# The end of a first image pair: two feed-forward chunks in whole batches, and the next pair's centring products in twos between them

## The edit

The up products of chunks 5 and 6 are issued as a whole chunk of eight, as those of chunks 2 to 4 are, and no longer as two halves with a centring product for each two up products. The centring products come in the groups (0, 1), (2, 3), (4, 5) and (6) between the batches of up and down products. ScalarE does the squares of a chunk's groups after all eight gelus of that chunk, and VectorE does the output of chunk 4 between the sums of groups 1 and 2 and that of chunk 5 after the sum of group 6. The banks of the sixteen up products change with it: both chunks now use 7, 1, 2, 3, 4, 7, 1, 2.

```diff
-    return banks if final else banks + [4, 1, 2, 3, 4, 1, 2, 3] + [4, 1, 2, 3, 4, 7, 2, 3]
+    return banks if final else banks + 2 * [7, 1, 2, 3, 4, 7, 1, 2]
...
+NEXT_GROUPS = {LN1_FROM: ((0, 1), (), (), (2, 3)), LN1_FROM + 1: ((4, 5), (6,), (), ())}
+NEXT_FIRST = {LN1_FROM: 2, LN1_FROM + 1: 3}
+
+
+def next_groups(c):
+
+    return [g for part in NEXT_GROUPS[c] for g in part]
...
                 for c in range(whole_chunks(final)[-1] + 1, NCH):
-                    for half in range(2):
-                        us = (2 * half, 2 * half + 1)
-                        for u in us:
-                            up(c, (2 * u, 2 * u + 1))
-                        if half == 0 and c + 1 < NCH:
-                            u_transposes(c + 1)
-                        if (c, half) == (LN1_FROM, 0) and not final:
-                            pe.wait_ge(ln3_out, groups_done + NT // 4)
-                        for u in us:
-                            if (c - LN1_FROM) * UC + u in range(NT // 4) and not final:
-                                ln1_product(pe, x1, (c - LN1_FROM) * UC + u)
-                        if c >= 2:
-                            for u in us:
-                                down(c - 1, u)
+                    up(c, range(2 * UC))
+                    if c + 1 < NCH:
+                        u_transposes(c + 1)
+                    first, second, _, last = NEXT_GROUPS[c]
+                    for g in first:
+                        ln1_product(pe, x1, g)
+                    for u in (0, 1):
+                        down(c - 1, u)
+                    for g in second:
+                        ln1_product(pe, x1, g)
+                    for u in (2, 3):
+                        down(c - 1, u)
+                    for g in last:
+                        ln1_product(pe, x1, g)
...
-                        g = (c - LN1_FROM) * UC + (j - 3) // 2
-                        if not final and j % 2 == 1 and 0 <= g < NT // 4:
+                    if not final and c >= LN1_FROM:
+                        for g in next_groups(c):
                             ln1_square(act, g)
...
-                    if not final:
-                        for u in range(UC):
-                            if c >= LN1_FROM and u == UC - 1:
-                                output(c - 1)
-                            if (c - LN1_FROM) * UC + u in range(NT // 4):
-                                ln1_squares_sum(dve, (c - LN1_FROM) * UC + u)
+                    if not final and c >= LN1_FROM:
+                        for g in next_groups(c)[:NEXT_FIRST[c]]:
+                            ln1_squares_sum(dve, g)
+                        output(c - 1)
+                        for g in next_groups(c)[NEXT_FIRST[c]:]:
+                            ln1_squares_sum(dve, g)
```

## What the kernel has to compute

```python
x = conv3x3_depthwise(x, kernel) + x               # (32, 56, 56, 64)
x = x + afno(_ln(x, n1_g, n1_b), ...)              # 2-D FFT over the image, per-block MLP, inverse FFT
x = _ln(x, n2_g, n2_b)
x = x + galerkin(x, ...)                           # k, v normalized per head; kv = k^T v / N; q kv; wo
x = _ln(x, n3_g, n3_b)
h = gelu(x @ w_up.T + b_up)                        # 64 -> 512
x = x + h @ w_down.T + b_down                      # 512 -> 64
```

## Baseline

| | |
|---|---|
| time, median of 3 runs | 358.87 us (357.98 to 358.94) |
| the profiled execution's own time | 360.08 us |
| its span on the slowest core | 357.7 us (the cores: 354.3 to 357.7) |
| TensorE products, busy | 330.7 us, 92% of the span |
| VectorE, ScalarE, GpSimd, busy | 239.7, 220.3 and 105.8 us |
| chain that ended last, by engine | TensorE 77%, VectorE 12%, ScalarE 5% |

### Profiler output for the unedited kernel

The page is one execution under the profiler, slowest core; times in us unless marked ns, Lnnn a source line. Parts: engine busy times, 40 slices in busy tenths (PEclk is TensorE's granted clock), DMA queues, the critical chain, the costliest instruction groups (busy, mean ns, idle before and its releaser), DMA issues.

```text
span 357.7 us, 6958 instructions; the slowest of 8 cores (354.3 to 357.7 us)
## 1 busy us (share of the span) xinstructions
PE 330.7 (92%) x2702; PEld 211.9 (59%) x2702; DVE 239.7 (67%) x442; ACT 220.3 (62%) x451; POOL 105.8 (30%) x120
## 2 busy tenths in 40 slices
PE   0999989999979998999989999999997998999994
PEld 0579953378648884434544894349755887344431
DVE  4978577865898959988545548876598877812111
ACT  1189457861589847836365547873378957775660
POOL 2235993279016701333300001330003650110000
PEclk9999999999999999989999999999998999999999
DMA  7841061000000000001010035000000000000111
GB/s 171 267 143 42 11 149 31 0 2 2 2 0 3 2 0 2 0 0 79 0 51 3 27 84 132 0 2 2 2 0 0 4 0 2 0 0 22 57 51 53
DMA packets 4895, 12.48 MB, mean 35 GB/s; under 512 B 896, under 2 KB 3712, under 8 KB 4608
## 3 DMA queue, kind: packets, MB, share of 16 engines
q1 hardware_dynamic: 4864, 12.04, 11.8%
HBM read 5.50 MB, written 3.21 MB: 24 GB/s over the span
## 4 chain that ended last, share of the span: by engine, by line
PE 77%; DVE 12%; ACT 5%; issue 2%; DMA 2%; SPq 0%; DVEq 0%
PE ps L1153 11%; PE ps L1139 11%; PE ps L960 7%; PE ps L973 7%; PE ps L1051 5%; PE ps L1067 4%; PE ps L939 4%; PE ps L540 3%; PE ps L1018 3%; PE ps L1030 3%; PE ps L1058 2%; DMA xin<-in_x_dram 2%; PE ps L1040 2%; DVE tk L1489 2%; PE ps L992 2%
## 5 line engine op out<-in xcount | busy, mean ns | idle before, releaser
L1349 ACT ACTIVATE big<-ps,up_b 128x448 f32<-128x448 f32 x112 | 61.1, 648 | 38.2 <-PE ps L1139 38.1
L1139 PE MATMUL ps<-u_sb,up_w 64*128 64x448 f32 x224 | 50.0, 559 | 2.5 <-ACT u_sb L1329 2.1
L1153 PE MATMUL ps<-big,kept_w 128*64 128x448 f32 x224 | 47.5, 563 | 0.0
L1664 POOL TENSOR_SCALAR ostage<-u_sb,second_w,y_b 128x448 f32<-128x448 f32 x14 | 18.8, 1343 | 82.4 <-DVE u_sb L1561 58.6
L1139 PEld LDWEIGHTS ps<-u_sb,up_w 64*128 64x128 f32 x224 | 21.1, 186 | 29.0 <-issue 18.6
L1223 ACT ACTIVATE big<-ps,kept_w 128x392 f32<-128x392 f32 (+1 forms) x64 | 33.1, 602 | 7.0 <-PE ps L960 7.0
L1392 DVE TENSOR_SCALAR big<-ps,kept_w 128x392 f32<-128x392 f32 (+1 forms) x64 | 36.2, 631 | 0.1
L1637 POOL TENSOR_TENSOR sx<-sx,sq 128x392 f32<-128x392 f32 (+1 forms) x14 | 14.6, 1042 | 72.7 <-DVE sq L1403 72.7
L468 DVE SCALAR_TENSOR_TENSOR x<-xin,first_w,x 128x440 f32<-128x440 f32 (+8 forms) x21 | 30.1, 1432 | 0.5
L960 PE MATMUL ps<-parts,l_w 32*128 32x392 f32 (+1 forms) x256 | 29.0, 532 | 1.2 <-DVE big L1392 1.1
L1051 PE MATMUL ps<-kv_w,flat 128*112 128x256 f32 x112 | 29.3, 388 | 0.0
(11 more groups left out here) (159 smaller groups left out, 629.3 us busy)
## 6 DMA issues: line engine op xcount, KB each, us to landing
parts<-parts SPq DMA_DIRECT2D x24, 98.0 KB, 2.2
xin<-in_x_dram SPq DMA_DIRECT2D x1, 1568.0 KB, 9.3
big<-in_prep_dram SPq DMA_DIRECT2D x1, 1345.0 KB, 13.3
out_dram<-ostage SPq DMA_DIRECT2D x2, 672.0 KB, 3.0
xin<-in_x_dram SPq DMA_DIRECT2D x1, 896.0 KB, 7.1
parts<-parts SPq DMA_DIRECT2D x8, 112.0 KB, 2.3
out_dram<-ostage SPq DMA_DIRECT2D x2, 448.0 KB, 2.4
out_dram<-ostage SPq DMA_DIRECT2D x4, 224.0 KB, 2.5
```

Source lines behind the costliest of these rows:

```text
L1139: pe.matmul(bank(banks[job], CH), up_w[rows, u * P:(u + 1) * P], u_sb[rows, c % U_SLOTS, :], start=True, stop=True).then_inc(up_mm, 1)
L1153: mm = pe.matmul(ps[b * C:(b + 1) * C, down_banks[c], 0:CH], wt["w_down"][:, u * C:(u + 1) * C], m_hid[:, c % 2, 2 * u + b, :], start=(u = ...
L1349: act.activation(m_hid[:, c % 2, j, :], bank(banks[job], CH), ACT.Gelu, bias=up_b[:, j // 2:j // 2 + 1]).then_inc(gelu_out, 1)
L1664: pool.tensor_scalar(ostage[:, c * CH:(c + 1) * CH], u_sb[:, c % U_SLOTS, :], col["n3_g"], y_b[:, :], ALU.mult, ALU.add).then_inc(res_out, 1)
```

## Timing with the edit

The edit saved 0.7% of the run time.

| | before | changed |
|---|---|---|
| time, median of 6 runs each | 358.90 us (357.98 to 359.60) | 356.51 us (355.36 to 356.91) |
| ratio, 95% interval | | 0.993 (0.9902 to 0.9958) |
| span of the cores in the profiled execution | 354.3 to 357.7 us | 350.8 to 354.4 us |
| first up product of chunk 5 to first row transform ("the stage") | 25.51 us | 23.52 us |

The kernel became 2.4 us faster. The stage can be read off the timeline of each core, and it is nearly the same on all eight: 25.50 to 25.52 us before, 23.51 to 23.53 us after. So 1.99 us of the gain lie there. What comes behind it did not change: on cores whose mean granted clock was 1.000, first row transform to the end of the span is 354.4 - 195.93 = 158.47 us before (core 4), and 350.9 - 192.60 = 158.30, 350.8 - 192.52 = 158.28 and 352.8 - 194.26 = 158.54 us after (cores 1, 4 and 6).

The account below looks back on a forecast made before the run. TensorE was taken to bound the end of the first pair and what follows; 1.45 + 0.65 + about 0.3 = 2.4 us saved gave 356.5 us, range 355.4 to 358.2.

Parts of the forecast that it names:

- The waits of the two centring products: End of first pair: products 3 and 5 lose their 0.65 and 0.80 us waits for VectorE's copies, 1.45 us saved.
- Centring products issued in twos and no longer singly: Products 2 to 5 on TensorE: 4.5 us as singles, 3.8 us as two pairs, 0.65 us saved.
- Whole batches that save a little at their seams: TensorE's whole batches in the stretch were to save a little at their seams; no separate size given.
- The wait before the row transforms: Final 0.62 us wait before the next pair's row transforms: some of it was to stay; about 0.3 us closes the sum.
- the closing chain: Named as the limit: after chunk 6's gelus, last sums end at 192.7 against 195.71, first row transform at 194.5.
- TensorE's own work: In the stretch before the row transforms, estimated to end at 194.5 to 195, against first transform at 194.5.
- The way to a slower kernel: Chunk 6's first up product waits for chunk 4's output, squares 2 and 3 precede its gelus: 360.5 us; slower 0.07.

## Looking back

### Why the prediction was right in its total, and wrong in three of its terms

The time was forecast at 356.5 us and measured at 356.51 us. The direction and the place were right: TensorE's waits at the end of the first pair. That the total agrees so closely is luck: the sum of 2.4 us was put together from terms that did not all hold, the stage (from the first up product of chunk 5 to the first row transform) gave 1.99 us, and the interval of the ratio, 0.9902 to 0.9958, leaves anything from 1.5 to 3.5 us.

**Main cause.** The kernel became faster because of the order of the squares on ScalarE. In the kernel before, a square stood behind gelus whose up products TensorE issued only after the next down products; VectorE's copy, which empties the bank, came after the square, and the centring product that wanted the bank waited: 0.65 us once and 0.80 us once. These are the gelus (line 1349), the squares (862) and the copies (868) of the kernel before that products 3 and 5 waited for:

```profile
178.70 1.16 ACT L1349 ACTIVATE big<-ps,up_b 128x448 f32<-128x448 f32 x2 [2.88 <-PE ps L1139]
179.75 0.60 ACT L862 ACTIVATE sq<-ps 112x512 f32<-112x512 f32 x1
180.38 0.69 DVE L868 COPY c<-ps 112x512 f32<-112x512 f32 x1 [3.24 <-ACT sq L862]
...
184.96 1.16 ACT L1349 ACTIVATE big<-ps,up_b 128x448 f32<-128x448 f32 x2 [3.07 <-PE ps L1139]
186.00 0.60 ACT L862 ACTIVATE sq<-ps 112x512 f32<-112x512 f32 x1
186.64 0.69 DVE L868 COPY c<-ps 112x512 f32<-112x512 f32 x1 [2.05 <-ACT sq L862]
```

ScalarE stood idle for 2.88 and 3.07 us in front of those gelus, while the squares behind them had their input from 176.06 and 182.26 us on, where products 1 and 3 end. The copies end at 181.07 and 187.33 us, and the two products start at 181.13 and 187.47 us.

With that order alone changed, and TensorE's program left as it was, the kernel took 356.56 us, against 359.47 us for the kernel before in runs beside it (ratio 0.9913, interval 0.9865 to 0.9961), and the stage fell from 25.51 to 23.11 us. With the batches and twos alone, and the squares at their old places, it took 358.06 us (ratio 0.9961, interval 0.9908 to 1.0014), and the stage fell to 24.99 us. The full change is at 23.52 us. So the order of the squares takes 2.40 us from the stage where TensorE works in half batches and 1.47 us where it works in whole ones; the whole batches take 0.52 us from it with the old order and add 0.41 us with the new one.

**The waits of the two centring products, 1.45 us: right in size, half right in cause.** Both waits are gone. The prediction saw the square that stood behind gelus, but then gave the credit to the pairs with a batch between them, in which the copies have time to finish. Batches between gain only 0.52 us while the squares stand among the gelus: with the squares at their old places both waits were gone too, but ScalarE was idle for 1.99 us in front of a square whose product was not there yet, the down products waited 0.91 us for a bank that a later gelu empties, and the up batch behind took 4.36 us. The Trainium skill, "TensorE: Matmul & The Clock Gate", section "Architectural detail: the array is 16× 32×32, not 1× 128×128", calls ScalarE and VectorE strictly first in, first out; the trace agrees, as in that run gelu 4 starts behind the square, at 176.93 us, though the eight up products were done by 174.99 us.

**Centring products issued in twos and no longer singly, 0.65 us: a mis-sized term, and not the work of the twos.** The forecast took 4.5 us for four singles and 3.8 us for two pairs from the rows' durations, which overlap at their ends. Cut from start to start and without their waits, the products 2 to 5 took 2.84 (2 and 3) + 2.95 (4 and 5) - 1.45 = 4.34 us, and in pairs 2 x 1.93 = 3.86 us: 0.48 us. And the twos were not needed for it. Products 2 and 3, and 4 and 5, stood next to each other in the program before; only the wait cut them into singles. With the squares moved alone they ran as pairs of 2.00 us by the rows as well.

**Whole batches that save a little at their seams: wrong for the up products.** Down products gained 0.84 us, of which 0.62 is the wait that ended and 0.22 the seams. But the 16 up products lost 0.79 us. With the banks 7, 1, 2, 3, 4, 7, 1, 2 the last three of eight wait for gelus 0, 1 and 2 of their own batch, and a batch takes 3.87 us where chunk 4's, in which only one bank comes back so soon, takes 3.42 us. With six banks in chunk 6 (1, 2, 3, 4, 7, 0, 1, 2) its batch took 3.34 us and the stage 22.99 us, 0.53 us less and 0.12 us less than with half batches and the squares moved; so there it was the banks, and not the whole batch as such, that lost time. The prediction had looked at the first product in bank 7, which did not wait, and not at the reuse within a batch.

**The wait before the row transforms, about 0.3 us: it was 0.62 us, all of it.** In the closing chain (the last squares, copies and sums) the last sum ended 21.63 us behind the stage's start, 0.9 us later than the 20.7 estimated. TensorE's own work, estimated to end 22.5 to 23.0 us behind the start, took the whole 23.52 us; it ended last, as the prediction had thought it might.

So 1.45 + 0.48 + 0.62 + 0.22 - 0.79 = 1.98 us, against 1.99 us in the stage. The forecast left out a cost of 0.79 us, set the gain of the twos too large and those of the last wait and the seams too small; the rest of the 2.4 us between the medians is not resolved by the traces.

**The way to a slower kernel,** priced at 360.5 us, did not come about. It had chunk 6's first up product wait for the output of chunk 4, with squares 2 and 3 ahead of the gelus, and both come 3 us late; 3 us on the forecast would be 359.5 us, and the prediction gives no sum for 360.5. In the changed kernel the output ended at 181.28 us and the product started at 182.47, right behind the centring products; the first gelu of chunk 6 waited 0.41 us for its product and none for the squares.

**What stays open:** whether half batches with the moved squares are faster than the whole change. Their stage is 0.41 us shorter, but 356.56 and 356.51 us, taken beside 359.47 and 358.90 us of the kernel before, are the same time within what was measured. Six banks for both chunks were not tried, and six banks in chunk 6 were run once (356.74 us), so that their 0.53 us is shown in the stage and not in the time.

### What to carry to other kernels

Where one engine mixes two chains in one program order, look for the operation that stands behind inputs which come later than its own: the wait that it causes shows two engines further, at whoever wants the buffer, and moving three such squares ahead cost TensorE nothing here. Before giving the gain to a reordering of the bottleneck engine, try the other engine's order alone; here it held the whole gain in the stage, and the larger rewrite gave 0.4 us of it back through its banks. When a batch is made longer, count after how many products each bank comes back, and compare with the consumer's pace.

### What the runs showed that was not expected

TensorE's busy time hid a wait. In the changed kernel it is busy for 23.52 of the 23.52 us of the stage, with 138 instructions; with other banks for one chunk the same 138 take 22.99 us, and that too is shown as busy throughout:

```profile
172.14:195.13 22.99, 22.99 (x138) 13.08 (x136) 12.43 (x21) 14.09 (x25) 1.29 (x2) 1.00 0.08 29
```

In the changed kernel the wait shows only in TensorE's weight loads (PEld), as 0.23 us "ACT big" before two pairs of loads. What differs is how the last up products go in step. In chunk 4's batch of 3.42 us the weight loads of the last products stand in one row of four (166.59, behind one wait of 0.52 us); in the slow batch they stand in two rows of two, 0.52 us apart:

```profile
166.59 0.37 PEld L1149 LDWEIGHTS ps<-u_sb,up_w 64*128 64x128 f32 x4 [0.52 <-ACT big L1359]
...
173.63 0.29 PEld L1149 LDWEIGHTS ps<-u_sb,up_w 64*128 64x128 f32 x2 [0.23 <-ACT big L1359]
174.15 0.29 PEld L1149 LDWEIGHTS ps<-u_sb,up_w 64*128 64x128 f32 x2 [0.23 <-ACT big L1359]
```

An up product uses 64 of the 128 rows of the array, and the two images' products use different halves. The single records of the products show what the rows add up: in chunk 4's batch the last two products start at 166.62 and 166.69 us and run side by side, as they do in the batch of 3.34 us (185.67 us both), while in the slow batch they start at 173.66 and 174.15 us, one behind the other. That a pair loses its overlap when the second product waits for a later gelu than the first fits these records, but was not tried by itself.
